# Filler matmuls around the tail of a four-stage transformer kernel

## What was changed

A helper `keep_busy(n)` issues `n` matmuls of `onesb` by the first 512 columns of `k1p` into `psG`. For the last batch alone, each unit of head group 3 gets one of them, and each step of the tail gets the number in `BUSY`, ahead of the step's own waits. 16 more come behind the walk, ahead of the wait for the plan, and 24 behind the two reads of tile numbers, ahead of the first expert transpose. Their result is never read. Ahead of `e3_0` TensorE waits for `q1a`, so that `psG` is free, and `k1c`, so that `k1p` is whole.

```diff
+        def keep_busy(n):
+
+            for _ in range(n):
+                mm(psG[:, :], onesb[:, :], k1p[:, 0:LK])
+
+        BUSY = {"oT0": 1, "oT1": 2, "outT": 2, "w1": 1, "w2": 3, "dT": 10, "logit": 1, "rank": 4}
+
         def pe_steps(pe):
...
             s["v1"] = v1
+
+            def busy_first(name, n):
+                then = s[name]
+
+                def f(b):
+                    if b == B - 1:
+                        if name == "e3_0":
+                            pe.wait_ge(*bact.after(b, "q1a"))
+                            pe.wait_ge(*k1_parts.after(b, "k1c"))
+                        keep_busy(n)
+                    then(b)
+
+                s[name] = f
+
+            for name in [f"e3_{i}" for i in range(8)]:
+                busy_first(name, 1)
+            for name in BUSY:
+                busy_first(name, BUSY[name])
             walk(s)
 
             pe.wait_ge(ew_loaded, 16)
             pe.wait_ge(b_rows_loaded, 48)
+            keep_busy(16)
             pe.wait_ge(plan_dve, PLAN)
             experts = {0: tile_expert(pe, 0), 1: tile_expert(pe, 1)}
+            keep_busy(24)
             pe_turn(pe, 0)
```

## What the kernel has to compute

```python
# stage C, first part: 16 heads, then W1, relu, W2
scores = einsum('bnhd,bmhd->bhnm', q, k) * scale
out = einsum('bhnm,bmhd->bnhd', softmax(scores), v).reshape(B, N, 128)
x = x + tanh(g_xattn[1]) * (relu(out @ W1 + b1) @ W2 + b2)
# second part: router, then the chosen expert
h = layernorm(x)
probs = softmax(h @ Wr); e = argmax(probs); p_max = max(probs)
x = x + tanh(g_ffn[1]) * p_max * (gelu(h @ W1[e] + b1[e]) @ W2[e] + b2[e])
```

## Baseline

| | |
|---|---|
| Median of 3 runs | 345.93 us (345.71 to 347.42) |
| The profiled execution's own time | 347.22 us |
| Its span, first to last instruction | 345.5 us |
| Mean granted TensorE clock | 0.881 |
| Busy, share of the span | TensorE 76%, weight load 42%, VectorE 57%, ScalarE 46%, GpSimd 28% |

### Its profile

One profiled execution on the slowest core, in us unless ns is written; L12 is line 12 of the kernel. 1 busy time (PEld: TensorE's weight loads), 2 busy tenths in 40 slices (PEclk: granted clock), 3 DMA queues, 4 the chain that ended last, 5 costly groups with the idle time before them and its releaser, 6 DMA issues.

```text
span 345.5 us, 7087 instructions
## 1 busy us (share of the span) xinstructions
PE 262.1 (76%) x2617; PEld 144.2 (42%) x2617; DVE 196.7 (57%) x509; ACT 159.7 (46%) x371; POOL 97.7 (28%) x224
## 2 busy tenths in 40 slices
PE   3689477586877999979769998989976422968874
PEld 1236134132432435544335453444432212858764
DVE  6953775538993789797895767676521161111211
ACT  2335324453256548675544857366851202323331
POOL 5003314522462213451413412310320120132323
PEclk9999699769996999999988999699987555598999
DMA  4697792830052010232101321030000008254410
GB/s 112 197 264 250 258 308 85 265 108 9 2 161 77 6 37 4 73 100 72 38 1 41 61 82 38 31 73 1 3 33 0 0 15 244 71 150 109 148 42 8
DMA packets 30032, 30.89 MB, mean 89 GB/s; under 512 B 5445, under 2 KB 25116, under 8 KB 29998
## 3 DMA queue, kind: packets, MB, share of 16 engines
q1 hardware_dynamic: 18029, 16.06, 16.8%
q10 hardware_dynamic: 11104, 12.78, 11.7%
q0 software_dynamic: 864, 1.59, 1.4%
HBM read 15.28 MB, written 15.42 MB: 89 GB/s over the span
## 4 chain that ended last, share of the span: by engine, by line
PE 46%; DVE 25%; ACT 8%; DMA 7%; POOL 6%; issue 6%; SPq 1%; POOLq 0%; ACTq 0%; DVEq 0%
PE psC L564 10%; DVE nmx L1454 8%; PE psB L564 7%; PE psA L564 7%; PE psX L569 5%; PE psG L569 5%; PE psD L569 5%; DMA pT<-row_dram 3%; ACT pT L1119 3%; DMA out_rows<-pT 3%; POOL rstd L1669 2%; PE psG L564 1%; PE psD L575 1%; DMA qs<-nmT 1%; DVE stat L1227 1%
## 5 line engine op out<-in xcount | busy, mean ns | idle before, releaser
L1454 DVE TENSOR_REDUCE nmx<-psB 128x1 f32<-128x512 f32 x128 | 82.9, 680 | 28.3 <-PE psB L564 27.5
L1119 ACT ACTIVATE pT<-psA 128x512 f32<-128x512 f32 x128 | 72.0, 599 | 15.2 <-PE psA L564 13.8
L564 PE MATMUL psB<-ks,qs 112*128 112x512 bf16 x128 | 49.8, 402 | 8.5 <-DVE nmx L1454 8.0
L564 PE MATMUL psA<-qs,ks 115*128 115x256 bf16 x256 | 50.2, 282 | 6.2 <-ACT pT L1119 4.2
L564 PE MATMUL psC<-pT,v_live 128*32 128x256 f32 x512 | 37.0, 439 | 0.7 <-ACT pT L1119 0.7
L564 PEld LDWEIGHTS psA<-qs,ks 115*128 115x128 bf16 x256 | 20.2, 99 | 32.3 <-ACT pT L1119 12.9
L1875 POOL DMA_INDIRECT out_rows<-pT x15 | 14.8, 983 | 43.8 <-DVE pT L1565 43.5
L564 PEld LDWEIGHTS psB<-ks,qs 112*128 112x128 bf16 x128 | 12.5, 100 | 29.1 <-DVE nmx L1454 19.9
L564 PEld LDWEIGHTS psC<-pT,v_live 128*32 128x32 f32 x512 | 17.5, 126 | 16.9 <-issue 9.1
L569 PE MATMUL psG<-guT,xqT 128*32 128x352 f32 x128 | 15.1, 551 | 3.5 <-DVE u L1324 3.5
L1051 ACT ACTIVATE p<-psD,nmx 128x512 f32<-128x512 f32 x8 | 5.5, 688 | 26.6 <-DVE nmx L1303 26.6
(11 more groups left out here) (227 smaller groups left out, 492.3 us busy)
## 6 DMA issues: line engine op xcount, KB each, us to landing
row_dram<-ou ACTq DMA_DIRECT2D x13, 650.0 KB, 6.2
w1s<-in_L_ffn_W ACTq DMA_DIRECT2D x15, 256.0 KB, 2.8
ks<-k_parts SPq DMA_DIRECT2D x16, 192.0 KB, 3.2
pT<-row_dram SPq DMA_DIRECT2D x15, 130.0 KB, 2.7
k_parts<-k1p SPq DMA_DIRECT2D x4, 384.0 KB, 3.2
qs<-q_parts SPq DMA_DIRECT2D x16, 96.0 KB, 3.5
k_parts<-k1p SPq DMA_DIRECT2D x4, 256.0 KB, 3.2
ctx_in<-in_ctx SPq DMA_DIRECT2D x4, 192.0 KB, 2.7
```

What stands on the lines that cost most here:

```text
L564: return nc.tensor.matmul(o, l, r, start=start, stop=stop, **k)
L1119: nc.scalar.activation(pT[:, o:o + 512], psA[:, (i % 2) * 512:(i % 2) * 512 + 512], ACT.Exp).then_inc(*probs.step(b, f"e{g}_{i}"))
L1454: nc.vector.tensor_reduce(nmx[:, col:col + 1], psB[:, (i % 2) * 512:(i % 2) * 512 + 512], AX_X, ALU.max, negate=True).then_inc(*maxima.ste ...
```

## Expected

TensorE, the largest part of the chain, was taken to bound the kernel, at about half clock from the tail into the first expert tiles. 347.22 + 0.3 - 1.55 - 2.75 - 3.7 = 339.5 us, range 336.7 to 343.6.

## Measured

The edit saved 1.6% of the run time.

The changed kernel took 339.6 us in the median of 19 runs (334.93 to 345.04), the kernel before 344.39 in the median of 19 (341.71 to 347.49): ratio 0.9835, 95% interval 0.9802 to 0.9867, some 5 us faster. The ratio leaves out runs more than 1.5% above the fastest of their kernel, the medians do not. The forecast was 339.5 with a range of 336.7 to 343.6. The profiled execution of the changed kernel has a span of 337.4 us.

The account below looks back on a forecast made before the run.

Parts of the forecast that it names:

- e3_0: Code name, not a run: a step of head group 3; the two new waits ahead of it hold nothing up.
- The clock as cause: From the tail into the first expert tiles TensorE runs at about half clock; dense extra matmuls should keep it full.
- Cost of the extra matmuls: Extra matmuls in group 3 and the tail hide in TensorE's waits, except two in group 3: together +0.3 us.
- Tail: Last batch's end at full clock: `values3` -1.55 us; `w1`, `w2`, `outT`, `dT` and `logit` together -2.75 us.
- The 16 and the 24: Between `rank` and the first expert transpose: the 16 cost nothing; the transpose may be 0.5 us late, 0.8 being free.
- rival A: Clock falls between the 16 and the 24, which run at half: about 341.5 us, 344.2 at worst; chance 0.17.
- First tiles: From the first expert transpose to tile 1's result, full clock gives -3.7 us from 11.13.
- That the gain passes on: Behind tile 1's result, its scatter leads to tile 6's rows by latencies, so the -3.7 us reaches the end.
- rival B: Expert rounds' scatters and row transfers are held by something else than results, losing the -3.7 us: 343.2; chance 0.06.
- C: The bursts don't hold the clock; it stays at half and all overhangs count: 12 us, 359; chance 0.06.
- D: Clock holds in group 3 and the tail, or the experts, but not both: 341 to 343.5 us; chance 0.11.
- the first weak place that the forecast names: Behind the ten matmuls ahead of `dT`, TensorE has some 1.6 us of nothing; a clock fall there costs some 1 us.

## Afterwards

### Why the prediction was right, point by point

*The clock as cause.* Right, and shown: the same matmuls with eight columns leave the clock at half and change nothing.

*Cost of the extra matmuls.* Right in the tail: each step still waited for its partner, 0.17 to 1.49 us. Right for group 3: ScalarE's six Exps took 3.26 us, 3.25 before, and from `e3_0` to `values3` it is 8.2 us instead of 7.8, so 0.4 for the forecast's 0.3.

*Tail.* Forecast -1.55 and -2.75 and +0.3, so -4.0; measured 27.9 to 24.1, -3.8. The two transposes of `dT` took 0.44 us, a little over the 0.38 of the earlier trace rows; `w1`, `w2` and `logit` have the forecast's lengths. Where the Trainium skill (TensorE: Matmul & The Clock Gate, "Part 4: PE-mode transpose") would leave transposes at the slow level, this trace does not agree: 0.69 became 0.44.

*The 16 and the 24.* Here rival A came in for a part, in the profiled execution. The pause between them was 2.38 us, about the 2.5 of the forecast, the clock fell behind it (0.84 in 276 to 280) and the 24 took 7.04 us in place of 5.3. The first transpose came 1.33 us behind its rows. The forecast allowed 0.8 without cost; without the pause tile 1's result comes 7.3 us behind the landing of the first rows, in the changed kernel 8.3, so 1.0 was lost. On seven places the same pause left the clock full, so this loss belongs to the execution, not to every run of the change.

*First tiles.* Forecast 11.13 to 7.4; measured 7.0 from the late transpose. Right in itself; counted from the landing of the first rows it is 11.2 to 8.3, so 2.9 of the 3.7 were there to be passed on.

*That the gain passes on.* This step failed: "latencies that hang on tile 1's result, so the gain passes on". It is rival B, which had 0.06. On five places the rest grows as tile 1's result comes earlier: 42.3 to 43.5 us in the four kernels with first tiles of 11 us, 45.3 to 46.1 in four of the five with 7, and 43.5 in the fifth. The growth lies ahead of tile 5's transpose: from tile 1's sum to it there are 2.8 to 4.2 us in the four and 5.1 to 6.6 in the five, and from it to the end 38.4 to 40.6 in all nine. The forecast followed tile 1's scatter to tile 6, which is the chain before; in the changed kernel the chain goes through tile 0's scatter to tile 5. These are tile 0's sum and tile 5's transpose in the kernel before:

```profile
298.69 0.35 DVE L1565 SCALAR_TENSOR_TENSOR pT<-psC,pT 128x128 f32<-128x128 f32 x1 [4.18 <-PE psC L564]
...
304.82 0.33 PE L895 MATMUL psX<-ident,pT 128*128 128x128 f32 x1 [0.67 <-DMA pT<-row_dram]
```

From the one to the other are 6.1 us, and 7.5 in the changed kernel (289.37 to 296.89); and tile 0's sum gains only 3.1 us on the first transpose (7.9 to 4.8), where tile 1's gains 4.1. Two things are shown: the wait for rows that a scatter must free (gone with seven places, and with it the growth: 32.6 to 32.7 in all four kernels with seven), and a scatter that takes 3.4 to 5.4 us instead of 2.3 when it comes 6.0 to 7.2 us behind the first rows instead of 9.1. The step followed tile 1 alone, took the latency behind its result for fixed, and looked at no transfer that would be met by coming earlier.

*The sum.* 339.5 against 339.6 hides two errors. It was made from an execution of 347.22 us, and the median over 19 runs is 344.39, so it should have begun 2.8 lower; and the -3.7 of the first tiles is, by the medians of the kernels with and without them, about -0.5 to -1. The two cancel, so the closeness of the number is luck. From the median the change gives 4.8 of the 7.7 forecast, and nearly all of it is the tail.

*Rivals C and D.* Not seen in the changed kernel: the clock held through the whole tail. In the two kernels with matmuls ahead of `logit` and `rank` of batch 2 it fell there, to 0.63 and 0.62, at the first weak place that the forecast names, and the tail was still the shortest, 23.0. The Trainium skill (TensorE: Matmul & The Clock Gate, "A second HAM failure mode: psum-queue depth-cycling") has a stream that goes up and down in clock with small pauses between its groups. The tail of the changed kernel does not show it, with waits of 0.17 to 1.49 us and a clock of 1.00.

### What to carry to other kernels

Idle time of TensorE ahead of short serial steps can be filled with matmuls into an unused bank, and the steps get faster if the clock is at half there; place each group ahead of the wait and size it below the wait at full clock, and leave no pause ahead of a large group, since the clock can fall there (it did behind 2.38 us in one kernel, and not behind 2.42 in another). Whether a stage that starts faster also ends earlier depends on what refills it: look at the ring behind it before counting the gain, since here two more places gave 10.5 us alone and made the rest of the change worth about 8 instead of 5. Make the sum from a median execution, or say how far off the profiled one is.

### What was not expected of the hardware

With five ring places the first scatter of 128 rows took 2.3 us to land where it was issued 9.1 us behind the first rows, and 3.4 to 5.4 us where it was issued 6.0 to 7.2 behind them; the cause stays open. And two executions that issue the same work differ by 4.5 us ahead of any change, with the granted clock falling at other places: `e3_0` began at 252.30 in the kernel before and at 247.81 in the changed one.
